# Choosing FFN rows by indirect transfers through memory instead of one-hot products, in a gated cross-attention and FFN kernel

**Trace summary.** How to read it: one execution, slowest core, us unless ns; L and a number is a source line. 1 busy time by engine, 2 the same in 40 slices (tenths; PEclk the granted TensorE clock), 3 DMA queues, 4 the chain that set the end, 5 groups by cost and what they waited for, 6 DMA issues and landing times.

```text
span 1067.6 us, 24079 instructions
## 1 busy us (share of the span) xinstructions
PE 1009.8 (95%) x8596; PEld 874.4 (82%) x8596; DVE 685.7 (64%) x2981; ACT 653.2 (61%) x2256; POOL 413.9 (39%) x767
## 2 busy tenths in 40 slices
PE   4899999999999999999999999999999999999775
PEld 3677788888888888888888888888888888888654
DVE  3766676676667666666666667676675767666532
ACT  3764856576575757657575665757566575757451
POOL 1334525344352534335353534434253343434220
PEclk9999999999999999999999999999999999999987
DMA  8210000101001010100001010000101010000000
GB/s 220 76 65 2 31 1 2 41 2 41 2 5 37 1 41 2 41 2 13 29 2 41 2 41 2 22 21 1 41 1 41 2 36 6 1 21 2 11 10 10
DMA packets 34822, 25.79 MB, mean 24 GB/s; under 512 B 14524, under 2 KB 34448, under 8 KB 34704
## 3 DMA queue, kind: packets, MB, share of 16 engines
q1 hardware_dynamic: 34704, 24.26, 7.6%
HBM read 20.06 MB, written 4.19 MB: 23 GB/s over the span
## 4 chain that ended last, share of the span: by engine, by line
PE 69%; POOL 11%; ACT 10%; DVE 8%; issue 1%; DMA 0%; SPq 0%; POOLq 0%; DVEq 0%; ACTq 0%
PE bkQK L456 13%; PE bkW L456 11%; PE bkC L456 9%; PE bkS L514 7%; PE bkO L547 5%; ACT pm L921 5%; PE bkA L456 3%; POOL xin L251 3%; POOL pm L383 3%; POOL stage L377 3%; PE bkO L525 2%; PE bkO L526 2%; PE bkO L549 2%; PE bkO L534 2%; PE bkB L637 2%; PE bkA L646 2%
## 5 line engine op out<-in xcount | busy, mean ns | idle before, releaser
L383 POOL TENSOR_SCALAR pm<-pm,ri 128x256 f32<-128x256 f32 (+1 forms) x512 | 211.1, 431 | 406.8 <-DVE ri L1234 406.8
L921 ACT ACTIVATE pm<-pm,mn 128x256 f32<-128x256 f32 (+1 forms) x512 | 226.0, 447 | 31.7 <-DVE mn L1229 31.7
L1229 DVE CUSTOM_DVE_ANT_0 pm<-bkS,mask 128x256 f32<-128x256 f32 (+1 forms) x512 | 151.8, 352 | 16.2 <-PE bkS L514 16.2
L897 ACT ACTIVATE p0F<-bkO 128x512 f32<-128x512 f32 x128 | 75.7, 592 | 86.2 <-PE bkO L526 85.4
L456 PE MATMUL bkQK<-zX,wqX 128*128 128x256 f32 x768 | 122.9, 296 | 2.9 <-DVE wkX L1198 2.9
L514 PE MATMUL bkS<-qkF 64*128 64x256 f32 (+1 forms) x1024 | 119.0, 351 | 0.0
L972 ACT ACTIVATE stage<-stage,mf 128x128 f32<-128x128 f32 x256 | 99.4, 392 | 23.5 <-DVE mf L1322 23.5
L456 PE MATMUL bkQK<-cX,wkX 128*128 128x256 f32 x768 | 113.4, 284 | 0.0
L514 PEld LDWEIGHTS bkS<-qkF 64*128 64x128 f32 x1024 | 88.6, 187 | 30.1 <-issue 22.5
L1238 DVE COPY p1F<-bkO 128x256 f32<-128x256 f32 x128 | 54.0, 422 | 85.6 <-PE bkO L534 84.4
L456 PE MATMUL bkW<-wvX,cX 128*128 128x512 f32 x384 | 104.8, 409 | 3.0 <-DVE wvX L1198 1.9
(11 more groups left out here) (168 smaller groups left out, 2065.8 us busy)
## 6 DMA issues: line engine op xcount, KB each, us to landing
xin<-in_x SPq DMA_DIRECT2D x16, 256.0 KB, 2.9
cin<-in_ctx SPq DMA_DIRECT2D x16, 256.0 KB, 3.3
x<-in_x SPq DMA_DIRECT2D x16, 256.0 KB, 3.8
out<-stage SPq DMA_DIRECT2D x16, 256.0 KB, 2.2
stage<-in_L_ffn_W SPq DMA_DIRECT2D x2, 640.0 KB
raw<-in_L_xattn_Wq SPq DMA_DIRECT2D x4, 256.0 KB, 5.6
raw<-in_L_xattn_Wk SPq DMA_DIRECT2D x4, 256.0 KB, 4.8
raw<-in_L_xattn_Wv SPq DMA_DIRECT2D x4, 256.0 KB, 4.1
```

The source lines that it names most:

```text
L383: eng.tensor_scalar(blk[:, o:o + w], blk[:, o:o + w], ri[:, p % 2, j:j + 1], 1.0, ALU.mult, ALU.mult).then_inc(nm, 1)
L897: eng.activation(dst, src, ACT.Copy).then_inc(done, 1)
L921: eng.activation(blk[:, o:o + w], blk[:, o:o + w], ACT.Exp, bias=mn[:, p % 2, j:j + 1], scale=-1.0, accum_out=sm[:, p % 2, j:j + 1]).then_ ...
L1229: eng.tensor_tensor_reduce(blk[:, o:o + w], src, mask[:, 2 * P - w:2 * P], 1.0, 3e38, ALU.add, ALU.min, mn[:, p % 2, j:j + 1]).then_inc(sm ...
```

**Old kernel.**

| what | before |
|---|---|
| median of three runs | 1068.95 us |
| the profiled execution: its own time, its span | 1069.3 us, 1067.6 us |
| TensorE (PE) busy | 1009.8 us (95%) |
| VectorE (DVE), ScalarE (ACT), GpSimd (POOL) busy | 685.7, 653.2, 413.9 us |
| share of PE in the chain that ended last | 69% |
| first of 40 slices: PE busy, in tenths | 4 |
| last two slices: PE busy, granted clock, in tenths | 7 and 5, 8 and 7 |
| loads and stores of 256 KB, issue to landing (median) | 2.2 to 3.8 us |

**Task.**

```python
x = x + tanh(g_xattn) * xattn(keys=ctx, queries=layernorm(x), values=ctx)
y = layernorm(x)
idx = top_k(y @ w_router, 128)                  # per batch
x_sel = take(y, idx)
h = rmsnorm(x_sel, g1); q, k, v = h @ W_qkv.T   # 16 heads of 16, causal
u = x_sel + attention(q, k, v) @ W_out.T
h2 = rmsnorm(u, g2)
x_proc = u + (silu(h2 @ W1.T) * (h2 @ W2.T)) @ W3.T
out = x + tanh(g_ffn) * y.at[idx].set(x_proc)
```

**Change tried.**

`perm`, `permT` and the products `F2` and `F15` are gone, with the copies and splits that fed them (`y_low`, `A0`, `A2`, `A14`, half of `V14`, `V15`). Now GpSimd scatters the 256 rows of y, x1 and token number by rank into a buffer in memory, a plain load brings the first 128 back, and at the end GpSimd scatters 128 finished rows over the output, after a plain store of all rows. All five streams are written out in a new order; the first weights are loaded in halves; `warm` transposes of the identity stand ahead of chosen steps at the start (23) and after the last attention scores (210); and the last batch uses free PSUM banks for half of its FFN scores and for two of its three gate chunks.

```diff
+ROW = 2 * D + 8
-        x1 = sb("x1", [P, 2, NT, D])
+        yx = sb("yx", [P, 2, NT, ROW])
+        by_rank = [nc.dram_tensor(f"by_rank{k}", (S, ROW), F32, kind="Internal").ap() for k in range(2)]
...
+            def load_selected(b):
+                eng.wait_ge(scd, b * 32 + 32)
+                need(eng, outs, 16, b, -16)
+                eng.dma_start(sel[:, b % 2, :], by_rank[b % 2][0:CAP, :]).then_inc(sel_in, 16)
...
+            def by_rank_rows(b):
+                eng.wait_ge(frk_u, b * 2 + 2)
+                need(eng, sel_in, 16, b, -16)
+                for t in range(NT):
+                    eng.indirect_dma_start(by_rank[b % 2], bass.IndirectOffsetOnAxis(ap=rank_u[:, t:t + 1], axis=0), yx[:, b % 2, t, :],
+                                           None, bounds_check=S - 1, oob_is_err=False).then_inc(scd, 16)
+
+            def selected_rows(b):
+                eng.wait_ge(ffin, b + 1)
+                eng.wait_ge(out_d, b * 16 + 16)
+                eng.indirect_dma_start(out_rows_flat, bass.IndirectOffsetOnAxis(ap=sel[:, b % 2, 2 * D:2 * D + 1].bitcast(U32), axis=0),
+                                       fin[:, :], None, bounds_check=B * S - 1, oob_is_err=False).then_inc(outs, 16)
...
             def keep_y(b):
-                eng.wait_ge(fyl, b + 1)
+                eng.wait_ge(scd, b * 32 + 32)
...
+            # GpSimd, iterations 1 to 14
+                normalise(i, 1)
+                ln2(i - 1)
+                by_rank_rows(i - 1)
+                normalise(i, 2)
+                normalise(i, 3)
+                rms1(i - 1)
+                normalise(i, 4)
+                keep_y(i - 1)
...
+            def warm(n, done, step):
+                if done > 0:
+                    eng.wait_ge(qk_cp, done)
+                else:
+                    eng.wait_ge(id1, 1)
+                for _ in range(n):
+                    eng.transpose(bkQK[:, 0:P], ident[:, :], ident[:, :])
...
-            def F2(b):
-                eng.wait_ge(fpm, b * 2 + 2)
-                eng.wait_ge(fyl, b + 1)
...
+            def F3(b):
+                eng.wait_ge(sel_in, b * 16 + 16)
+                for c in range(NC):
+                    mm = eng.transpose(bkB[:, c * P:(c + 1) * P], sel[:, b % 2, c * P:(c + 1) * P], ident[:, :])
...
-            def F15(b):
-                eng.wait_ge(fx_lo, b + 1)
...
+            # TensorE, after the last attention
+            F1(B - 1)
+            warm(60, 128, 'F3 15')
+            F3(B - 1)
+            F12(B - 2, 2)
+            F4(B - 1)
+            warm(7, 128, 'F5 15')
+            F5(B - 1)
...
```

More of the change, by code:

```diff
@@ L440, in _ @@
[L440 to L447, removed]
+            prep(0)
+            normalise(0, 0)
+            normalise(0, 1)
+            normalise(0, 2)
@@ L892, in _ @@
-            iteration(B + 1, tail=True)
+            warm(9, 0, 'prep_Tc 0')
+            prep_Tc(0)
+            warm(4, 0, 'prep_Tx 0')
+            prep_Tx(0)
+            warm(10, 0, 'proj 0 0')
+            proj(0, 0)
+            scores(0, 0)
+            proj(0, 1)
+            v_proj(0, 0, 0)
+            scores(0, 1)
+            proj(0, 2)
+            p_T0(0, 0)
+            v_proj(0, 0, 1)
+            p_T1(0, 0)
+            pv(0, 0)
+            scores(0, 2)
+            p_T0(0, 1)
@@ new lines, in _ @@
+            proj(0, 3)
+            p_T1(0, 1)
+            v_proj(0, 1, 0)
+            scores(0, 3)
+            pv(0, 1)
+            v_proj(0, 1, 1)
+            weight_unit(0)
+            weight_unit(1)
+            proj(0, 4)
+            weight_unit(2)
+            weight_unit(3)
+            p_T0(0, 2)
+            weight_unit(4)
+            weight_unit(5)
+            p_T1(0, 2)
+            weight_unit(6)
+            weight_unit(7)
+            pv(0, 2)
+            scores(0, 4)
+            weight_unit(8)
@@ new lines, in _ @@
+            weight_unit(9)
+            p_T0(0, 3)
+            proj(0, 5)
+            p_T1(0, 3)
+            weight_unit(10)
+            weight_unit(11)
+            pv(0, 3)
+            scores(0, 5)
+            weight_unit(12)
+            proj(0, 6)
+            weight_unit(13)
+            weight_unit(14)
+            p_T0(0, 4)
+            wo(0, 0)
+            p_T1(0, 4)
+            scores(0, 6)
+            weight_unit(15)
+            pv(0, 4)
+            weight_unit(16)
+            proj(0, 7)
@@ new lines, in _ @@
+            p_T0(0, 5)
+            prep_Tx(1)
+            weight_unit(17)
+            weight_unit(18)
+            p_T1(0, 5)
+            scores(0, 7)
+            pv(0, 5)
+            weight_unit(19)
+            prep_Tc(1)
+            weight_unit(20)
+            p_T0(0, 6)
+            weight_unit(21)
+            proj(1, 0)
+            for i in range(1, B - 1):
+                p_T1(i - 1, 6)
+                if i > 1:
+                    F7(i - 2, 2)
+                v_proj(i, 0, 0)
+                if i > 1:
+                    F7(i - 2, 3)
+                pv(i - 1, 6)
+                scores(i, 0)
+                if i > 1:
+                    F8(i - 2)
+                p_T0(i - 1, 7)
+                proj(i, 1)
+                p_T1(i - 1, 7)
+                v_proj(i, 0, 1)
+                pv(i - 1, 7)
+                scores(i, 1)
+                if i > 1:
+                    F10(i - 2)
+                p_T0(i, 0)
+                proj(i, 2)
+                p_T1(i, 0)
+                wo(i - 1, 1)
+                pv(i, 0)
+                scores(i, 2)
+                if i > 1:
+                    F11(i - 2)
+                p_T0(i, 1)
+                proj(i, 3)
+                p_T1(i, 1)
+                if i > 1:
+                    F12(i - 2, 0)
+                pv(i, 1)
+                scores(i, 3)
+                F1(i - 1)
+                proj(i, 4)
+                if i > 1:
+                    F12(i - 2, 1)
+                p_T0(i, 2)
+                v_proj(i, 1, 0)
+                if i > 1:
+                    F12(i - 2, 2)
+                p_T1(i, 2)
+                scores(i, 4)
+                pv(i, 2)
+                if i > 1:
+                    F13(i - 2, 0)
+                v_proj(i, 1, 1)
+                p_T0(i, 3)
+                F3(i - 1)
+                proj(i, 5)
+                p_T1(i, 3)
+                F4(i - 1)
+                pv(i, 3)
+                scores(i, 5)
+                F5(i - 1)
+                proj(i, 6)
+                p_T0(i, 4)
+                F6(i - 1, 0)
+                p_T1(i, 4)
+                wo(i, 0)
+                pv(i, 4)
+                scores(i, 6)
+                if i > 1:
+                    F13(i - 2, 1)
+                p_T0(i, 5)
+                proj(i, 7)
+                F7(i - 1, 0)
+                p_T1(i, 5)
+                F7(i - 1, 1)
+                prep_Tx(i + 1)
+                pv(i, 5)
+                F6(i - 1, 1)
+                scores(i, 7)
+                prep_Tc(i + 1)
+                p_T0(i, 6)
+                if i > 1:
+                    F14(i - 2)
+                proj(i + 1, 0)
@@ new lines, in _ @@
+            F7(B - 3, 2)
+            p_T1(B - 2, 6)
+            v_proj(B - 1, 0, 0)
+            pv(B - 2, 6)
+            scores(B - 1, 0)
+            F7(B - 3, 3)
+            proj(B - 1, 1)
+            p_T0(B - 2, 7)
+            v_proj(B - 1, 0, 1)
+            p_T1(B - 2, 7)
+            scores(B - 1, 1)
+            pv(B - 2, 7)
+            F8(B - 3)
+            p_T0(B - 1, 0)
+            wo(B - 2, 1)
+            p_T1(B - 1, 0)
+            proj(B - 1, 2)
+            F10(B - 3)
+            v_proj(B - 1, 1, 0)
@@ new lines, in _ @@
+            pv(B - 1, 0)
+            scores(B - 1, 2)
+            F11(B - 3)
+            p_T0(B - 1, 1)
+            proj(B - 1, 3)
+            p_T1(B - 1, 1)
+            F12(B - 3, 0)
+            scores(B - 1, 3)
+            pv(B - 1, 1)
+            F1(B - 2)
+            v_proj(B - 1, 1, 1)
+            F12(B - 3, 1)
+            proj(B - 1, 4)
+            p_T0(B - 1, 2)
+            F12(B - 3, 2)
+            p_T1(B - 1, 2)
+            scores(B - 1, 4)
+            pv(B - 1, 2)
+            F3(B - 2)
@@ new lines, in _ @@
+            proj(B - 1, 5)
+            p_T0(B - 1, 3)
+            F4(B - 2)
+            p_T1(B - 1, 3)
+            scores(B - 1, 5)
+            pv(B - 1, 3)
+            F13(B - 3, 0)
+            F5(B - 2)
+            proj(B - 1, 6)
+            p_T0(B - 1, 4)
+            F6(B - 2, 0)
+            p_T1(B - 1, 4)
+            wo(B - 1, 0)
+            pv(B - 1, 4)
+            scores(B - 1, 6)
+            p_T0(B - 1, 5)
+            F7(B - 2, 0)
+            F7(B - 2, 1)
+            F13(B - 3, 1)
@@ new lines, in _ @@
+            p_T1(B - 1, 5)
+            F6(B - 2, 1)
+            proj(B - 1, 7)
+            pv(B - 1, 5)
+            scores(B - 1, 7)
+            F14(B - 3)
+            p_T0(B - 1, 6)
+            F7(B - 2, 2)
+            F7(B - 2, 3)
+            p_T1(B - 1, 6)
```

(470 more changed lines are left out.)

906 lines of the change are left out of this document (204 added, 702 removed).

**Forecast.** The prediction took TensorE as the bound in the middle (busy for 296.57 of 300 us). Middle, start and tail summed to 1069 - 25 - 4 - 4 = 1036 us, between 1022 and 1055 us.

**Outcome.** The kernel now needs 17.2% more time.

The changed kernel takes 1254.44 us (median of four runs, 1253.7 to 1256.26) against 1070.25 us in the same session: 1.172 times as long, 95% interval 1.170 to 1.175. The profiled execution has a span of 1254.5 us. TensorE is busy for 84% of it (before 95%), at a mean granted clock of 0.917 (before 0.986); GpSimd is busy for only 446.1 us (36%).

What follows compares the result with a forecast made beforehand.

Steps and rivals of the forecast that it cites:

- What TensorE no longer does in the middle comes off the time: Middle: TensorE drops two one-hot products and perm's transposes, 1.82 us a batch in about 14 batches, 25 us less.
- GpSimd could eat into the sum: Each batch: three indirect issues stand on GpSimd ahead of normalisations that TensorE's transposes wait for; no size in the sum.
- a stop of TensorE in each batch: Every batch: GpSimd held up, TensorE stands 3 us, 48 us in all, ending about 1084 us; little weight, slower 0.06.
- Two scatters and a load: Last batch: two scatters in sequence and a load, at plain transfers' 2.2 to 3.8 us, delay selected rows about 6 us.
- Some 10 us back in the tail: Last batch: fewer bank waits, last product and splits gone, granted clock above 0.72; some 10 us back, tail 4 us less.
- The fixed length of the warm transposes: Risk without a size: the 210 warm transposes are a fixed length that may overshoot the gaps they fill.
- The start, 4 us less: Start: first weights in halves and the context transposed first, PE busy 4.17 of 16 us before; estimated 4 us less.

**Why the prediction was wrong.**

The forecast was 1036 us (1022 to 1055), faster; it came out at 1254 us, 17% slower than before. **The main cause is the place of the new transfers in GpSimd's in-order stream.** In each batch the scatters stand ahead of a normalisation of the attention weights and wait there for ranks that are worked out at that very time, and the indirect store stands ahead of a normalisation of the FFN's weights and waits for rows that are finished at the end of the iteration. TensorE waited 124.6 us behind the first and 49.6 us behind the second, and its clock fell behind the stops (0.91 granted in the middle, 1.00 before). With the two transfers moved behind those normalisations and nothing left out, the kernel took 1120.9 us, 134 us less. With scatters that stay in their place but do not wait for the ranks it took 1118.8 us, and with both changes 1038.9 us: every transfer is still made, but these last two versions leave out the choice and take the first 128 tokens of each batch.

- *What TensorE no longer does in the middle comes off the time; the products are worth 1.82 us a batch, 25 us in all.* About right as a price, for a TensorE that does not stop. In the version at 1038.9 us the period from batch to batch was 59.7 us against 61.9 us before: 2.2 us less, of which 0.7 us are short waits of the kernel before that are gone too. The whole middle gave 19 us, because the last two batches of it took 10 us more than before (125.8 against 116.0 us between the last projections of batches 13 and 15); no run separates why. In the changed kernel the stops came on top: its period is 75.2 us.
- *GpSimd could eat into the sum: three indirect issues a batch stand in its stream ahead of normalisations that TensorE waits for.* This is the step that failed. The sum put nothing for it. The prediction named a stop of TensorE in each batch as the way to a slower kernel, with the wait for the ranks in it, and put it at 3 us a batch with little weight, because GpSimd was busy for only 126 of 300 us. A busy share says how much work an engine has, not when it may do it. In the trace the stops are 8.2 and 3.5 us in one batch. The Trainium skill, in "PSUM — Partial Sum Buffer", section "Engine vs sequencer instructions", says that the queues of ScalarE, VectorE and GpSimd are strictly first in, first out; the trace agrees, with GpSimd idle for 10.8 us ahead of a scatter while the normalisation behind it, set free at 379.3 us, began only at 388.2 us.
- The first stop could have been read from the new streams: the transposes of the scores (`F1`), from which the ranks come, stand on TensorE two steps ahead of the transposes that need `normalise(i, 2)`, and this normalisation stands behind the scatters. From `F1` to those transposes the chain takes 11.0 us, the two steps between take 2.8 us; 8.2 us are left. VectorE's order made the chain longer: ahead of the comparisons its stream has a gate chunk that waits for the second of the two steps, so that the comparisons began 4.1 us after `F1` and none of TensorE's work here hid any of what follows.
- Clock: the stops cost more than their length. Without them the period is 15.5 us shorter (75.2 to 59.7), and the two stops are 11.7 us of this. The rest is TensorE's busy time: for the same number of matmuls (5767 in 11 batches) it fell from 63.5 to 59.7 us a batch, with a granted clock of 0.91 with the stops and 1.00 without them.
- *Two scatters and a load, by plain transfers, about 6 us more in the last batch.* About right: the selected rows of the last batch are transposed 20.1 us after the start of the last projection of attention, 13.1 us before the change. But the same path lies in every batch, and there the prediction gave it no price. When the scatters alone were moved behind the normalisation, it became the next limit: VectorE waited 85.8 us in all for the selected rows, TensorE 35.8 us, and the time fell only to 1196 us. (With both moves, the rows came 7.8 us after the ranks in one batch, and VectorE stood for 5.2 us of them.)
- *Some 10 us back in the tail.* Mis-sized: 3.7 us came back (52.3 to 48.6 us from that transpose to the end), though the granted clock rose as forecast (0.78 to 0.93 from the last projection on). TensorE waits 4.1 us for a normalisation behind the indirect store of the batch before, and from the last addition to the end it is 6.1 us through the indirect store, where a plain store took 2.6 us. The fixed length of the warm transposes, which the prediction named as a risk, may have its part: about 15 of the last 64 us of the chain that ended last are warm transposes. How many of them are too many was not tested. The tail became 3.3 us longer, not 4 us shorter.
- *The start, 4 us less.* Mis-sized to the good: 9.8 us. TensorE is busy for 11.76 of the first 16 us (4.17 before), 4.9 us of it warm transposes. Which part of the new start gave how much was not tested.

The sum by stretches (start, middle, end) is -9.8 + 193.4 + 3.3 = +186.9 us, the difference of the spans. The rival was that the transfers are a burden wherever they stand. It fell: with all 48 and no wait for ranks the kernel was 2.8% faster than before, and the new order of the streams was in it too. There the rows land in order and not by rank, but a scatter's median time from issue to landing is 2.8 us in that kernel and in the changed one. A version that leaves nothing out, with the transfers moved, the ranks worked out 3.2 us earlier on VectorE (2.9 instead of 6.1 us after the transposes of the scores) and the rows used later, took 1056.9 us, 1.1% faster than before. That the remaining 18 us to the version without the wait for ranks could be hidden as well was not tried.

**What to carry to other kernels.**

A transfer that waits for data is an instruction like any other in an in-order stream: put it where its data is ready, behind whatever the bounding engine needs next. Write down the chain that it waits for and the work that covers it (here 11.0 us from the scores against 2.8 us of work), and look whether the chain itself waits for that work, as it did here through VectorE's order. A round trip through memory that replaces work on the bounding engine has to fit (7.8 us here) between producer and first use on every engine that touches the result; removing the first wait shows the next. When a rare event in the list of risks has a mechanism that can be read from the streams, price it before giving it a small chance; an engine's busy share does not price it.

**What the runs showed of the hardware.**

An indirect scatter of 128 rows cost GpSimd about 1.04 us (33.3 us for 32), and 0.8 us more lay between the ranks and the first one (385.03 to 385.81 us in one batch). Its record on GpSimd ends before the data is there: in the last batch the second scatter's data took 2.73 us more, the load 2.52 us:

```profile
1198.30 0.09 DVE yx L1441
...
1200.58 2.73 DMA by_rank<-yx,rank_u
...
1203.33 2.52 DMA stage<-by_rank
...
1205.88 0.44 PE bkB L663 x2
```

The Trainium skill, "Perfetto Trace Analysis", section "DMA Instruction — SWDGE (GPSIMD)", says that the record of such a transfer ends when its descriptors are written and not when the data has moved; the trace agrees with these 2.73 us. The transfers did not hold TensorE up by themselves: in the version without the wait for ranks, with 48 of them, it was busy for 299.99 of 300 us at a granted clock of 1.00, and a matmul of the query projection took 293 ns on average (294 before).
